# Inverse square roots by a bit guess and Newton steps on VectorE, a sigmoid built from the exponential, and late output products moved into later steps

### What does this kernel compute?

```python
def _layernorm(x, axis=-1, eps=1e-05):
    m = jnp.mean(x, axis=axis, keepdims=True)
    v = jnp.var(x, axis=axis, keepdims=True)
    return (x - m) / jnp.sqrt(v + eps)
...
# A: attention over a context, 16 heads of 16, with bias and mask
x = x + jnp.tanh(g_xattn[0]) * _L0_xattn_ref(_layernorm(x), ctx_1024, mask, bias, ...)
# B: causal attention, 8 heads of 64; each token and head uses one of 8 experts
#    gates = sigmoid(x @ w_gate); sel = argmax(gates); gm = one_hot(sel) * gates
#    values and outputs go through the chosen expert, scaled by gm
x = x + jnp.tanh(g_ffn[0]) * _L0_ffn_ref(_layernorm(x), ...)
# C: attention over the context, 16 heads of 64; a second layernorm inside
x = x + jnp.tanh(g_xattn[1]) * _L1_xattn_ref(_layernorm(x), ctx_1024, ...)
# D: product-key experts: rmsnorm, two top-8 lists, top-8 of their 64 sums,
#    gelu(xn . expert_down) * relu(score), times expert_up
x = x + jnp.tanh(g_ffn[1]) * _L1_ffn_ref(_layernorm(x), ...)
return x
```

### What was edited?

Every inverse root is found on VectorE: the number's bits, read as an integer, times -0.5 plus a constant give the first guess, and three Newton steps of three operations follow. The gates are made as 1 / (1 + exp(-z)): ScalarE's `Exp`, then an addition and a reciprocal on VectorE. The late outputs go one tile each into steps 12 to 15 of B's batch 0, each with its update.

```diff
+NEWTON, SEED = 3, float(0x5F3759DF)
+ROOT = 1 + 3 * NEWTON
...
-    def on_scalar(self, eng, b, part):
-        kind, r = self.kinds[part]
-        if kind == "add eps":
-            eng.wait_ge(self.eps_added.sem, self.eps_added.at(b, r + 1))
-            eng.activation(self.std, self.ve, ACT.Sqrt).then_inc(self.root_ready.sem, 1)
+    def find_root(self, eng, b, r):
+        root, n = self.r2 if r else self.rstds[b % self.kept], ROOT * r
+        eng.wait_ge(self.eps_added.sem, self.eps_added.at(b, r + 1))
+        eng.tensor_scalar(root.bitcast(I32), self.ve.bitcast(I32), -0.5, SEED, ALU.mult, ALU.add).then_inc(self.root_step.sem, 1)
+        for k in range(NEWTON):
+            eng.wait_ge(self.root_step.sem, self.root_step.at(b, n + 3 * k + 1))
+            eng.tensor_tensor(self.t1, root, root, ALU.mult).then_inc(self.root_step.sem, 1)
+            eng.wait_ge(self.root_step.sem, self.root_step.at(b, n + 3 * k + 2))
+            eng.scalar_tensor_tensor(out=self.t2, in0=self.t1, scalar=-0.5, in1=self.ve, op0=ALU.mult, op1=ALU.mult
+                                     ).then_inc(self.root_step.sem, 1)
+            eng.wait_ge(self.root_step.sem, self.root_step.at(b, n + 3 * k + 3))
+            eng.scalar_tensor_tensor(out=root, in0=self.t2, scalar=1.5, in1=root, op0=ALU.add, op1=ALU.mult
+                                     ).then_inc(self.root_step.sem, 1)
...
         if kind == "root":
-            n, root = (base, rstd) if r == 0 else (base + 7, self.r2)
-            eng.wait_ge(self.root_ready.sem, self.root_ready.at(b, r + 1))
-            eng.reciprocal(root, self.std).then_inc(self.step.sem, 1)
-
-            eng.wait_ge(self.step.sem, self.step.at(b, n + 1))
-            eng.tensor_tensor(self.t1, root, root, ALU.mult).then_inc(self.step.sem, 1)
-            eng.wait_ge(self.step.sem, self.step.at(b, n + 2))
-            eng.tensor_tensor(self.t2, self.t1, self.ve, ALU.mult).then_inc(self.step.sem, 1)
-            eng.wait_ge(self.step.sem, self.step.at(b, n + 3))
-            eng.tensor_scalar(self.t1, self.t2, -0.5, 1.5, ALU.mult, ALU.add).then_inc(self.step.sem, 1)
-            eng.wait_ge(self.step.sem, self.step.at(b, n + 4))
-            eng.tensor_tensor(root, root, self.t1, ALU.mult).then_inc(self.step.sem, 1)
-            eng.wait_ge(self.step.sem, self.step.at(b, n + 5))
+            self.find_root(eng, b, r)
+            eng.wait_ge(self.root_step.sem, self.root_step.at(b, ROOT * (r + 1)))
...
-                def late_outputs():
-
-                    for g in range(A_.groups):
-                        eng.wait_ge(m["A.compacted"][g], 16 * A_.group * B)
-                    for t in range(QT):
-                        for kc in range(KC):
-                            last = eng.matmul(XO[t // 2][:, t % 2 * D:(t % 2 + 1) * D], late_whole[:, kc, t * P:(t + 1) * P],
-                                              late_w[:, kc, :], start=(kc == 0), stop=(kc == KC - 1))
-                        last.then_inc(late_made, 1)
+                def late_output(t):
+
+                    if t == 0:
+                        for g in range(A_.groups):
+                            eng.wait_ge(m["A.compacted"][g], 16 * A_.group * B)
+                        eng.wait_ge(val_scaled.sem, val_scaled.at(0, VU))
+                    if t >= 2:
+                        eng.wait_ge(late_added, t - 1)
+                    for kc in range(KC):
+                        last = eng.matmul(XO[t % 2][:, 0:D], late_whole[:, kc, t * P:(t + 1) * P], late_w[:, kc, :],
+                                          start=(kc == 0), stop=(kc == KC - 1))
+                    last.then_inc(late_made, 1)
...
                         if b == 0 and UP + c < VU:
                             values(b, range(UP + c, UP + c + 2))
+                        elif b == 0:
+                            late_output(i)
...
-                    eng.activation(gates, FB[:, 0:QT * 64].rearrange("p (a e) -> p a e", e=EB), ACT.Sigmoid
+                    eng.activation(gates, FB[:, 0:QT * 64].rearrange("p (a e) -> p a e", e=EB), ACT.Exp, scale=-1.0
                                    ).then_inc(gate_ready.sem, 1)
...
+                    eng.tensor_scalar(gates, gates, 1.0, None, ALU.add).then_inc(pick.sem, 1)
+                    eng.wait_ge(pick.sem, pick.at(b, 1))
+                    eng.reciprocal(gates, gates).then_inc(pick.sem, 1)
+                    eng.wait_ge(pick.sem, pick.at(b, 2))
                     eng.tensor_reduce(top, gates, AX.X, ALU.max).then_inc(pick.sem, 1)
...
                         if b == 0 and UP + c < VU:
                             values(b, UP + c, UP + c + 2)
+                        elif b == 0:
+                            late_update(i)
```

More of the change, by code:

```diff
@@ L249, in __init__ @@
         self.rstds, self.shifts = [take(tiles) for _ in range(kept)], [take(tiles) for _ in range(kept)]
-        self.std, self.ve, self.r2, self.t1, self.t2 = (take(tiles) for _ in range(5))
+        self.ve, self.r2, self.t1, self.t2 = (take(tiles) for _ in range(4))
         self.eps_added = Signal(nc, ctx, name + "_eps_added", len(self.eps))
-        self.root_ready = Signal(nc, ctx, name + "_root_ready", len(self.eps))
-        self.step = Signal(nc, ctx, name + "_stat_step", 2 * tiles + (5 if second is None else 13))
+        self.root_step = Signal(nc, ctx, name + "_root_step", ROOT * len(self.eps))
+        self.step = Signal(nc, ctx, name + "_stat_step", 2 * tiles + (0 if second is None else 3))
         self.done = Signal(nc, ctx, name + "_xn_ready", tiles if xstage is not None else 1)
-    def on_scalar(self, eng, b, part):
-        kind, r = self.kinds[part]
-        if kind == "add eps":
-            eng.wait_ge(self.eps_added.sem, self.eps_added.at(b, r + 1))
-            eng.activation(self.std, self.ve, ACT.Sqrt).then_inc(self.root_ready.sem, 1)
+    def find_root(self, eng, b, r):
[11 more added lines that the diff above has]
+                                     ).then_inc(self.root_step.sem, 1)
     def on_vector(self, eng, b, part):
@@ L279, in on_vector @@
             eng.tensor_tensor(self.t1, rstd, rstd, ALU.mult).then_inc(self.step.sem, 1)
-            eng.wait_ge(self.step.sem, self.step.at(b, base + 6))
+            eng.wait_ge(self.step.sem, self.step.at(b, base + 1))
             eng.tensor_tensor(self.t2, self.t1, var, ALU.mult).then_inc(self.step.sem, 1)
-            eng.wait_ge(self.step.sem, self.step.at(b, base + 7))
+            eng.wait_ge(self.step.sem, self.step.at(b, base + 2))
             eng.tensor_scalar(self.ve, self.t2, self.eps[1], None, ALU.add).then_inc(self.eps_added.sem, 1)
         if kind == "root":
-            n, root = (base, rstd) if r == 0 else (base + 7, self.r2)
-            eng.wait_ge(self.root_ready.sem, self.root_ready.at(b, r + 1))
-            eng.reciprocal(root, self.std).then_inc(self.step.sem, 1)
-            eng.wait_ge(self.step.sem, self.step.at(b, n + 1))
-            eng.tensor_tensor(self.t1, root, root, ALU.mult).then_inc(self.step.sem, 1)
-            eng.wait_ge(self.step.sem, self.step.at(b, n + 2))
-            eng.tensor_tensor(self.t2, self.t1, self.ve, ALU.mult).then_inc(self.step.sem, 1)
-            eng.wait_ge(self.step.sem, self.step.at(b, n + 3))
-            eng.tensor_scalar(self.t1, self.t2, -0.5, 1.5, ALU.mult, ALU.add).then_inc(self.step.sem, 1)
-            eng.wait_ge(self.step.sem, self.step.at(b, n + 4))
-            eng.tensor_tensor(root, root, self.t1, ALU.mult).then_inc(self.step.sem, 1)
-            eng.wait_ge(self.step.sem, self.step.at(b, n + 5))
+            self.find_root(eng, b, r)
+            eng.wait_ge(self.root_step.sem, self.root_step.at(b, ROOT * (r + 1)))
             if r == 1:
-                eng.tensor_tensor(rstd, rstd, root, ALU.mult).then_inc(self.step.sem, 1)
-                eng.wait_ge(self.step.sem, self.step.at(b, n + 6))
+                eng.tensor_tensor(rstd, rstd, self.r2, ALU.mult).then_inc(self.step.sem, 1)
+                eng.wait_ge(self.step.sem, self.step.at(b, base + 3))
         if kind == "write" and self.xn is None and r == 0:
@@ L640, in _ @@
                 for b, t, u, n in bursts():
[L641 to L647, removed]
                     if b == B - 1 and (t, u) == (5, 0):
@@ L850, in b_attention @@
         xt_made, xt_ready = m["B.turned"], sig("xnT_ready", KC)
-        gate_made, gate_ready, pick = sig("gate_made", 1), sig("gate_ready", 1), sig("pick_step", 6)
+        gate_made, gate_ready, pick = sig("gate_made", 1), sig("gate_ready", 1), sig("pick_step", 8)
         val_made, val_scaled, v_ready = sig("val_made", VU), sig("val_scaled", VU), sig("v_ready", VU)
@@ L955, in turn_hits @@
                 def turn_hits(b):
-                    eng.wait_ge(pick.sem, pick.at(b, 6))
+                    eng.wait_ge(pick.sem, pick.at(b, 8))
                     eng.wait_ge(q_ready.sem, q_ready.at(b, 1))
@@ L977, in values @@
                         h, t = VALUES[n]
```

(60 more changed lines are left out.)

### What does the profiler show before the change?

How to read it: one execution, slowest core, us unless ns; L and a number is a source line. 1 busy time by engine, 2 the same in 40 slices (tenths; PEclk the granted TensorE clock), 3 DMA queues, 4 the chain that set the end, 5 groups by cost and what they waited for, 6 DMA issues and landing times. The chain is left out here.

```text
span 2267.7 us, 45821 instructions
## 1 busy us (share of the span) xinstructions
PE 2191.4 (97%) x18276; PEld 1472.7 (65%) x18276; DVE 1692.4 (75%) x4590; ACT 882.8 (39%) x2022; POOL 118.2 (5%) x128
## 2 busy tenths in 40 slices
PE   7999998999999999998999999999989999999998
PEld 3555554445755755775555555556678989898997
DVE  6888885867567566545887787877598888989895
ACT  5887883331322311402655555556322122111210
POOL 4541401000000000000000000000000000000000
PEclk9999999999999999999999999999999999999999
DMA  5111003000000003001000000001200000000000
GB/s 176 24 38 46 22 15 153 1 1 0 1 1 0 1 1 112 1 1 49 1 1 1 1 1 1 1 1 57 92 3 1 2 11 2 2 11 1 2 11 10
DMA packets 24163, 48.64 MB, mean 21 GB/s; under 512 B 5008, under 2 KB 13456, under 8 KB 22928
## 3 DMA queue, kind: packets, MB, share of 16 engines
q1 hardware_dynamic: 23952, 45.71, 6.0%
HBM read 37.57 MB, written 2.10 MB: 17 GB/s over the span
## 5 line engine op out<-in xcount | busy, mean ns | idle before, releaser
L2274 PE MATMUL banks<-work,big 128*128 128x128 f32 x2048 | 253.2, 278 | 2.0 <-PEq L371 1.3
L598 ACT ACTIVATE work<-banks,work 128x512 f32<-128x512 f32 x256 | 174.8, 687 | 198.1 <-DVE work L722 197.9
L2274 PEld LDWEIGHTS banks<-work,big 128*128 128x128 f32 x2048 | 246.6, 193 | 7.5 <-issue 3.2
L1068 PE MATMUL banks<-big,work 128*128 128x256 f32 x1024 | 241.3, 380 | 0.0
L2367 ACT ACTIVATE work<-banks 128x512 f32<-128x512 f32 x128 | 76.5, 597 | 403.6 <-PE banks L2274 400.2
L992 PE MATMUL banks<-big,work 128*128 128x512 f32 x512 | 228.4, 600 | 1.5 <-DMA big<-in_B_val 1.5
L1068 PEld LDWEIGHTS banks<-big,work 128*128 128x128 f32 x1024 | 195.6, 191 | 33.5 <-issue 1.9
L1876 ACT ACTIVATE work<-work 128x512 f32<-128x512 f32 x256 | 181.0, 711 | 0.0
L992 PEld LDWEIGHTS banks<-big,work 128*128 128x128 f32 x512 | 96.3, 191 | 116.1 <-issue 112.6
L722 DVE TENSOR_REDUCE work<-banks 128x2 f32<-128x1024 f32 x128 | 150.5, 1218 | 7.2 <-PE banks L454 7.1
L1289 DVE CUSTOM_DVE_ANT_0 work<-banks,work 128x512 f32<-128x512 f32 (+3 forms) x128 | 57.6, 488 | 120.1 <-PE banks L1008 117.6
(11 more groups left out here) (250 smaller groups left out, 3841.9 us busy)
## 6 DMA issues: line engine op xcount, KB each, us to landing
work<-work SPq DMA_DIRECT2D x152, 32.0 KB, 2.0
big<-in_bias SPq DMA_DIRECT2D x16, 256.0 KB, 5.1
big<-in_B_val SPq DMA_DIRECT2D x8, 512.0 KB, 6.8
big<-in_B_out SPq DMA_DIRECT2D x1, 4096.0 KB, 18.9
big<-in_D_downT SPq DMA_DIRECT2D x4, 1024.0 KB, 5.4
big<-in_D_up SPq DMA_DIRECT2D x1, 4096.0 KB, 15.3
wc<-in_ctxT SPq DMA_DIRECT2D x1, 2048.0 KB, 7.6
wab<-in_L_ffn_w_q SPq DMA_DIRECT2D x1, 2048.0 KB, 9.4
```

What stands on the lines that cost most here:

```text
L598: eng.activation(prob[:, n % NS * PAIR + j, :], SB[n % 2][:, j, :], ACT.Exp, bias=low[:, n % NS, j:j + 1], accum_out=rowsum[:, n % NS, j:j ...
L1068: last = eng.matmul(XO[qt // 2][:, qt % 2 * D:(qt % 2 + 1) * D], spread[:, c % NG, qt * P:(qt + 1) * P], w_out[:, c, :], start=False, stop ...
L2274: last = eng.matmul(HP[n % 2][:, q * P:(q + 1) * P], down[:, (n * NJ + q) * KC + kc, :], xnT[par][:, kc, :], start=(kc == 0), stop=(kc == ...
```

### How long did it take before?

| what | value |
|---|---|
| time, median of 3 | 2263.27 us |
| the profiled execution's own time | 2269.79 us |
| its span | 2267.7 us |
| PE busy | 2191.4 us (97%) |
| DVE busy | 1692.4 us (75%) |
| ACT busy | 882.8 us (39%) |
| table loads before L260 (`Sqrt`) | 18, 1283 ns each |
| before L1845 (`Ln`) and L1849 (`Exp`) | 4 and 4 |
| before L1144 (`Sigmoid`) | 4 |
| before the exponentials L598 and L1174 | 10 and 9 |

### What was expected?

The prediction took TensorE to bound the kernel, busy 2191.4 of 2267.7 us, so gains come only from its gaps and the slow stretches behind them. 2263.3 - 9.3 - 2.5 - 1 + 2 = 2252.5 us, range 2246 to 2260.

### Faster or slower?

Run time stayed within half a per cent, down by 0.21%.

The changed kernel takes 2260.80 us (median of 20 runs, 2255.93 to 2262.76) against 2264.74 us for the kernel before (20 runs, 2262.25 to 2269.77). The ratio is 0.9979, 95% interval 0.9972 to 0.9985: about 4.8 us faster by the ratio, 3.9 us by the medians, where 10.8 us were forecast. The profiled execution of before was 5 us above that kernel's median, so the traces differ by more, 9.9 us of span; part of what stage A gains in them is this execution's own low clock (0.97 over the stage, 1.00 after).

The account below looks back on a forecast made before the run.

Parts of the forecast that it names:

- The late outputs: B's first batch: 3.6 us of TensorE work moved into waits of steps 12 to 15, net about 2.5 us gained.
- the price on VectorE: On VectorE: roots' five or six extra operations, gates' two extra passes (1 us a batch), mostly in its waits; 2 us charged.
- Stage A's root: In the first attention, TensorE's waits and slow stretches behind ScalarE's roots sum to 9.3 us, most of which should go.
- The other roots: Root at the end of the first attention, 1.35 us; third stage and experts, where ScalarE has slack, 1 us.
- the forecast way to slower: VectorE's added work, 24 roots and the gates, delays TensorE in full, 30 us against 13 won, giving 2280 us.

### Why was the prediction wrong?

It forecast 2252.5 us, 10.8 us less than before, with a range of 2246 to 2260. The direction was right, but the measured 2260.80 us lies outside, with a gain of 4 to 5 us.

**The main cause.** At the end of B's batches 0 to 2 the addition and the reciprocal of the next batch's gates stand ahead of the last copy of transposed probabilities in VectorE's queue. They take 0.29 + 1.75 us; TensorE waits 1.88 us for the copy where it waited 0.62 us, its granted clock falls (0.57 as a mean over the next 4 us), and 16 matmuls take 4.06 us, not 2.37. That is 3 us, three times; the other two waits are 2.24 and 1.87 us. With the sigmoid back on ScalarE and nothing else undone the kernel took 2251.60 us, and with the copy moved ahead of the gates and every operation kept it took 2251.36 us: 9.2 and 9.4 us less than the changed kernel (8.2 and 10.0 us by the ratios to the kernel before).

**The step that failed** is the price on VectorE. The prediction put the two added passes over the gates at 1 us a batch, with no row behind this estimate, held that most of VectorE's added work falls where it waits anyway, and charged 2 us for all of it. The passes took 2.04 us, and the trace of before had only 0.90 us of idle time on VectorE at this place, between the end of the gates' operations and the copy. The longer wait then cost more in clock (1.7 us) than in waiting (1.3 us), a mechanism that the prediction itself had used for stage A but not for the waits that the change could make. All together it cost 9.2 us in place of 2.

The Trainium skill, "VectorE: DVE Perf Modes", in "First, the fixed hardware budget", says that the reciprocal is an iterative divide with a repeat count of 8. The trace is in line with a dear operation: it took 1.75 us for 128x256, where the other passes over the same tile take 0.42 to 0.43 us.

**Stage A's root** was forecast as 9.3 us with the root at the stage's end, 8.0 us without it. Stage A's own roots alone, moved to VectorE with all else as before, gave 2255.36 us, 9.3 us less than the kernel before beside it (8.4 us by the ratio, 0.9963). The mechanism held: the waits of 2.11 us went, and the stretches of half clock behind them. That the size came so close is partly luck, as two errors of the sum stand against each other. It had a slow stretch of 1.5 us behind the first wait and 0.14 us behind the second; the trace of before has 4.6 us behind the second and 3.0 us behind the third, and that of the kernel with only the late outputs moved, whose stage A is the same, 3.1 us and none. And this term had nothing for new waits in A, and the one charge of 2 us for VectorE had to serve for all stages: the ten operations, 0.2 us apart, stand ahead of an operation that TensorE waits for, 0.81 us behind the first of these roots, and such waits are 2.3 us in all of A where they were 0.3 us.

The Trainium skill, "ScalarE: Activation LUTs", in "What ACT_TABLE_LOAD costs", gives 1283 ns for a load, which the trace shows, and 1380 ns of draining with it, which it does not: the load at 49.94 us starts 0.02 us after the operation before it, ends at 51.22, and its function starts at 51.23. Here the measurement decides: two loads with their two functions took 2.92 us in all.

**The late outputs** were forecast as 2.5 us gained. Moved alone they gave 2261.38 us, 3.2 us less (ratio 0.9986, interval 0.9976 to 0.9997). They stand in the gaps of steps 12 to 15, and where they had stood TensorE waits 0.44 us, not the 1 us assumed. Of the gain 2.3 us is at one place, and most of that is clock, as in A: in step 13 TensorE waited 1.36 us and then ran 16 matmuls in 4.04 us, and now waits 0.69 us and runs them in 2.37 us.

**The other roots** were forecast as 2.35 us (1.35 us at the end of A, 1 us in C and D). Alone they gave 2263.33 us against 2264.62 us beside them, a ratio of 1.0000 (0.9991 to 1.0009). The wait of 1.35 us at the end of A went. In C TensorE's waits for one copy by VectorE fell from 5.3 to 2.8 us, and those for a copy by ScalarE rose from 2.9 to 5.3 us. From C's first transposition to the end the traces with the new roots take 1221.6 to 1222.8 us, no less than the 1220.9 and 1222.2 us of two with the old ones, so the forecast 1 us is not seen there; why one wait took the other's place in C was not tested. Gain and cost were not taken apart either, but their sum is nil within 2 us for 20 roots with five more operations each. So the forecast way to slower, 30 us of delay by VectorE's added work in full, did not come: the cost that the runs show is the 9.2 us of the part that stood ahead of one copy and the 2.0 us of new waits in A, which A's 9.3 us already holds.

The terms alone, 9.3 + 3.2 + 1.3 (by medians) = 13.8 us, less 9.2 us for the gates, make 4.6 us; the medians of the whole change differ by 3.9 us and its ratio stands for 4.8 us. Each term is uncertain by 2 to 3 us, so this agreement is closer than the runs can vouch for.

### What carries over to other kernels?

Price work that is added to an engine by what stands behind it in that engine's queue: an engine that idles a quarter of the time can have 0.9 us of room at the one place that counts. When the added work can't shrink, look first for an operation behind it that another engine waits for, and put that one ahead; here this swap is worth 9.4 us without removing anything. A gap on TensorE of about 2 us, here even one of 1.36 us, should be priced with its clock, both where a change removes one and where it makes one; and since such a stretch did not follow every gap, the price is a range.

### What did the runs show of the hardware?

- A wait of TensorE of 1.88 us between busy stretches was followed by matmuls at the lower level of the clock: 16 of them took 4.06 us, not 2.37, at a mean granted clock of 0.57 over 637.2 to 641.2 us. With a wait of 0.57 us at the same place they took 2.38 us. So 1.3 us more of waiting cost 3.0 us.
- The length of the wait alone did not settle it. In the trace of before the wait of 2.11 us at 219.88 us was followed by a granted clock of 0.81 over 215 to 225 us and 0.85 over the next 10; in the trace of the kernel with only the late outputs moved a wait of 2.12 us at the same place was followed by full clock (1.00 over 215 to 235 us). A wait of 1.36 us in B was followed by 16 matmuls in 4.04 us, those of 0.57 to 0.69 us at such places by 2.37 to 2.38 us.
- The reciprocal of a 128x256 float32 tile on VectorE took 1.75 us, four times a multiplication of the same tile (0.43 us), while a 128x4 reciprocal took 0.17 us, hardly more than the multiplications beside it (0.16 us).
- The first guess of a root, a multiplication and an addition on int32 views, took 0.16 us for 128x4, the same as its float neighbours.
- In the trace of before one load of ScalarE's tables stands ahead of `Ln` and one between `Ln` and `Exp` in A, 1.28 us each (49.94 and 51.45 us): going from the softmax's exponential to `Ln` and back held ScalarE for 2.9 us with 0.4 us of work in it. Taking this away was worth 9.3 us of the kernel's time, over the three roots that stand inside A.
